# A graph layer's last 16 edge chunks reordered on chip, and the first 14 dense blocks started on a computed count

### What does this kernel compute?

```python
h = maximum(layernorm(x), 0)                      # x: 100000 x 128, float32
W = ssp(edge_attr @ W_f1 + b_f1) @ W_f2 + b_f2    # 25000 edges, 20 features each
W = W * edge_weight[:, None]                      # ssp(t) = softplus(t) - log 2
msg = (h @ W_in2f)[dst] * W
agg = segment_sum(msg, src, 100000)
out = x + ssp(agg @ W_o1 + b_o1) @ W_o2 + b_o2
```

### Which lines change?

Of the last 16 chunks (33 to 48) the 64 tiles of 128 edges are reordered. In each of these chunks the edges with `src` below 14 * 1024 take the first places and the others follow. The order is found by counting with TensorE, and a one-hot matrix product puts features, `src`, `dst` and weight (each split in three bf16 parts) in their places; the results are stored in the DRAM tensor `paid`, 16 stores of 80 x 512 bf16 with one clear after each. The first quarters of the 16 placed chunks become the new chunks 33 to 36, the second quarters 37 to 40, and so on, with which the loop goes on. If no placed chunk has more than 128 such edges, the first 14 blocks of `agg` are final after 37 chunks, and a computed count (`needed`) makes SyncE wait for 37 chunks instead of 49. SyncE then loads `agg` for 14 blocks, stores 12 and refills places of `x` before it waits for the last add. The bias of these 12 blocks is added by TensorE instead of GpSimd.

```diff
+NATURAL = 33
+PART = CHUNKS - NATURAL
+PTILES = PART * TPC
+LOW_BLOCKS = 14
+LOW_NODES = LOW_BLOCKS * ROWS
+LOW_CHUNKS = NATURAL + PART // TPC
+EARLY = LOW_BLOCKS - 2
+FIELDS = RBF + 3
+PAY = 80
+FBUFS = 4
+FLIGHTS = 20
+SCRATCH = 30
@@ queue of SyncE
+            for n in range(PART):
+                sp.wait_ge(paid_sb, n + 1)
+                sp.dma_start(paid[n, :, :], pay_out[n % 2][0:PAY, :]).then_inc(paid_out[n % 2], 16)
+                clear(n)
+            for k in range(2):
+                sp.wait_ge(paid_out[k], 16 * (PART // 2))
+            for j in range(TPC):
+                by_field = paid[:, 3 * RBF : 3 * FIELDS, j * P : (j + 1) * P]
+                sp.dma_start(met[j * PART : (j + 1) * PART, :].rearrange("n (r c) -> n r c", c=P), by_field).then_inc(s_met, 16)
...
+            sp.wait_ge(s_vals, 1)
+            sp.dma_start(src_padded[NATURAL:CHUNKS, :].rearrange("n (j c) -> (n j) c", c=P), src_moved).then_inc(s_moved, 16)
+            for n in range(PART, 3 * GROUP):
+                paced_clear(n)
...
+            for n in range(GROUP, 2 * GROUP):
+                next_src(n)
...
+            for n in range(4 * GROUP, CHUNKS):
+                next_src(n)
+                if n > NATURAL:
+                    load_feats(n - 1)
+            load_feats(CHUNKS - 1)
...
+                eager = max(0, min(m, EAGER) - 3)
+                return min(LATE, eager + max(0, m - EAGER) * (LATE - EAGER + 3) // (XSLOTS + LATE - EAGER - 14))
...
+            low_done = sp.value_load(needed[0:1, 0:1], min_val=16 * LOW_CHUNKS, max_val=16 * CHUNKS)
+            for j in range(TPC):
+                sp.wait_ge(scattered[j], low_done)
+            for m in range(ASLOTS):
+                load_agg(m, m)
+            for m in range(EARLY):
+                more_agg(min(m + ASLOTS + 1, LOW_BLOCKS))
+                store(m)
+                sent += 1
+                refill(refills(m))
+                if m % 2:
+                    load_x_over_rows(rows_left[0], rows_left[0] - len(x_more))
+                    rows_left.pop(0)
+            more_agg(LOW_BLOCKS)
+            for m in rows_left:
+                load_x_over_rows(m, m - len(x_more))
+            sp.wait_ge(agg_done, 1)
+            for m in range(EARLY, BLOCKS):
@@ queue of GpSimd
+                if t == SCRATCH * TPC:
+                    gp.wait_ge(cols_set, 1)
+                    gp.wait_ge(s_moved, 16)
...
-            for m in range(BLOCKS):
-                gp.wait_ge(x_in[m % XSLOTS], 16 * (m // XSLOTS + 1))
+            for m in range(EARLY, BLOCKS):
+                gp.wait_ge(x_in[m % FLIGHTS], 16 * (m // FLIGHTS + 1))
@@ queue of ScalarE
+            def cast_feats(n):
+                act.wait_ge(feat_in_dma[n % FBUFS], 16 * ((n - NATURAL) // FBUFS + 1))
+                act.wait_ge(a1_ps, n)
+                act.activation(feat_rows[0:PAY, :], feat_in_rows[n % FBUFS], ACT.Copy).then_inc(fT_sb, 1)
+            def cut_parts():
+                by_tile = feats[:, NATURAL:CHUNKS, :].rearrange("q n (i k) -> q (n i) k", k=RBF)
+                act.wait_ge(s_feat, 32)
+                act.activation(rest[:, :, 0:RBF], by_tile, ACT.Copy).then_inc(rest_set, 1)
+                for k in range(3):
+                    act.wait_ge(rest_set, 2 + k)
+                    act.activation(pay[:, :, k * RBF : (k + 1) * RBF], rest[:, :, 0:RBF], ACT.Copy).then_inc(part_cut, 1)
+                    act.activation(pay[:, :, fields_at(k)], rest[:, :, RBF:FIELDS], ACT.Copy).then_inc(part_cut, 1)
+            def evac_paid(n):
+                act.wait_ge(paid_ps, n + 1)
+                if n >= 2:
+                    act.wait_ge(paid_out[n % 2], 16 * (n // 2))
+                act.activation(pay_out[n % 2][0:PAY, :], bank[n % 2][0:PAY, :], ACT.Copy).then_inc(paid_sb, 1)
...
+            cut_parts()
+            for n in range(PART):
+                evac_paid(n)
@@ queue of TensorE
+                pe.matmul(ps_a1[:, :], w1_parts[:, :], feat_rows[:, :], start=True, stop=True).then_inc(a1_ps, 1)
...
+            pe.matmul(bank[6][:, 0:PTILES], tri, is_low, start=True, stop=True)
+            pe.matmul(bank[6][:, PTILES : 2 * PTILES], ones_bf[:, :], is_low, start=True, stop=True).then_inc(s_cum, 1)
+            for n in range(PART):
+                pe.wait_ge(placed, n + 1)
+                if n == 0:
+                    pe.wait_ge(part_cut, 7)
+                else:
+                    pe.wait_ge(paid_sb, n - 1)
+                for i in range(TPC):
+                    mm = pe.matmul(bank[n % 2][0:PAY, :], pay[:, n * TPC + i, :], place[n % 2][:, i, :], start=i == 0, stop=i == TPC - 1)
+                mm.then_inc(paid_ps, 1)
+            pe.wait_ge(paid_sb, PART)
+            pe.wait_ge(s_par, 16 * 11)
+            pe.wait_ge(s_init, 14)
             pe.wait_ge(s_prep, 6)
             transpose_feats(0)
             filter_1(0, first=True)
             step(0, first=True)
             step(1, second=True)
-            with pe.Fori(2, CHUNKS - 1) as n:
+            pe.wait_ge(s_vals, 1)
+            pe.wait_ge(onward_sb, 1)
+            for r in range(3):
+                tr = pe.transpose(ps_last[:, r * PTILES : (r + 1) * PTILES], vals[:, r * P : (r + 1) * P], ident[0:PTILES, 0:PTILES])
+            tr.then_inc(vals_ps, 1)
...
+                parts = bo2_parts[:, :, :].rearrange("p j d -> p (j d)") if biased_by_pe else None
+                rows_product(ps_o[u % RING], act2[u % RING], wo2, parts).then_inc(o_ps, 1)
@@ queue of VectorE
+                dve.tensor_scalar(by_chunk(is_low), quads(1), float(LOW_NODES + 1), None, ALU.is_lt).then_inc(s_lows, 1)
+                for k in range(3):
+                    op = dve.tensor_copy(by_field(k), quads(k))
+                op.then_inc(rest_set, 1)
+                dve.wait_ge(s_lows, 1)
+                dve.wait_ge(s_cum, 1)
...
+                own(dve.tensor_tensor(lows, b[:, :, 3], total[:, :, 3], ALU.add))
+                own(dve.tensor_tensor(cum, below, before, ALU.add))
+                own(dve.tensor_tensor(
+                    by_chunk(pos), lin.rearrange("p (a i) -> p a i", a=1).to_broadcast([P, PART, TPC]), by_chunk(cum), ALU.subtract
+                ))
+                own(dve.tensor_tensor(by_chunk(pos), by_chunk(pos), each(lows), ALU.add))
+                own(dve.tensor_tensor(cum, cum, pos, ALU.subtract))
+                own(dve.tensor_tensor(cum, cum, is_low, ALU.mult))
+                own(dve.tensor_tensor(pos, cum, pos, ALU.add))
+                width = PART
+                while width > 1:
+                    width //= 2
+                    own(dve.tensor_tensor(lows[:, 0:width], lows[:, 0:width], lows[:, width : 2 * width], ALU.max))
+                own(dve.tensor_scalar(lows[:, 0:1], lows[:, 0:1], float(P), float(16 * (CHUNKS - LOW_CHUNKS)), ALU.is_gt, ALU.mult))
+                dve.tensor_scalar(needed[:, :], lows[:, 0:1], float(16 * LOW_CHUNKS), None, ALU.add).then_inc(s_need, 1)
...
+            def take_part(k):
+                dve.wait_ge(part_cut, 2 * k + 3)
+                fields = rest[:, :, RBF:FIELDS]
+                dve.tensor_tensor(fields, fields, pay[:, :, fields_at(k)], ALU.subtract)
+                dve.tensor_tensor(rest[:, :, 0:RBF], rest[:, :, 0:RBF], pay[:, :, k * RBF : (k + 1) * RBF], ALU.subtract).then_inc(rest_set, 1)
+            def set_places(n):
+                if n >= 2:
+                    dve.wait_ge(paid_ps, n - 1)
+                for i in range(TPC):
+                    k = n * TPC + i
+                    op = dve.tensor_scalar(place[n % 2][:, i, :], iota_c, pos[:, k : k + 1], None, ALU.is_equal)
+                op.then_inc(placed, 1)
+            def join_vals():
+                dve.wait_ge(s_met, 64)
+                m = [met[:, k * 3 * P : (k + 1) * 3 * P] for k in range(3)]
+                own(dve.tensor_tensor(vals, m[0], m[1], ALU.add))
+                own(dve.tensor_tensor(vals, vals, m[2], ALU.add))
+                dve.tensor_copy(src_moved, vals[:, P : 2 * P]).then_inc(s_vals, 1)
...
+            find_places()
+            for k in range(2):
+                take_part(k)
+            for n in range(PART):
+                set_places(n)
+                if n % 2 and n // 2 < GROUP:
+                    stats_of(n // 2, n // 2, 0)
             for part in range(NEWTON + 1):
                 finish_stats(0, part)
             enter_group(0)
             for c in range(GROUP):
                 step(c, c, 0, first=c == 0)
+                if c == 0:
+                    join_vals()
+                elif c == 1:
+                    set_moved()
...
-                if k == 0:
-                    dve.wait_ge(biased, m + 1)
+                if k == 0 and m < EARLY:
+                    dve.wait_ge(x_in[m], 16)
+                elif k == 0:
+                    dve.wait_ge(biased, m - EARLY + 1)
```

(228 more changed lines are left out.)

43 lines of the change are left out of this document (29 added, 14 removed).

### What does the profiler show before the change?

How to read it: one execution, slowest core, us unless ns; L and a number is a source line. 1 busy time by engine, 2 the same in 40 slices (tenths; PEclk the granted TensorE clock), 3 DMA queues, 4 the chain that set the end, 5 groups by cost and what they waited for, 6 DMA issues and landing times.

```text
span 957.8 us, 17513 instructions
## 1 busy us (share of the span) xinstructions
PE 700.3 (73%) x5338; PEld 631.3 (66%) x5338; DVE 595.1 (62%) x1929; ACT 503.3 (53%) x981; POOL 721.4 (75%) x502
## 2 busy tenths in 40 slices
PE   0069999589799799799996000089788888888885
PEld 0058888578688688688885000088688777878885
DVE  4266787387587577677663000068778777787775
ACT  0045555446455455455652000078677777877874
POOL 6777777777788888888778788799999964455440
PEclk9999999989999899899999555589999999999998
DMA  6977789988344454444885954589999999999997
GB/s 160 374 311 277 269 301 344 405 314 310 72 68 57 61 65 69 59 60 66 203 235 103 317 78 57 79 311 411 419 418 419 419 419 419 420 419 420 419 420 292
DMA packets 94275, 247.60 MB, mean 259 GB/s; under 512 B 12908, under 2 KB 40639, under 8 KB 87956
## 3 DMA queue, kind: packets, MB, share of 16 engines
q1 hardware_dynamic: 59732, 221.44, 59.2%
q0 software_dynamic: 34496, 25.72, 18.4%
HBM read 131.32 MB, written 115.79 MB: 258 GB/s over the span
## 4 chain that ended last, share of the span: by engine, by line
POOL 34%; DMA 28%; PE 16%; issue 13%; ACT 3%; DVE 3%; SPq 1%; ACTq 0%; DVEq 0%; POOLq 0%
DMA agg_in_sb<-agg 23%; POOL agg L394 20%; POOL rows_io L382 14%; PE bank L528 5%; DMA agg<-rows_io,agg_idx 3%; PE bank L636 3%; PE bank L577 2%; PE bank L565 2%; PE bank L520 2%; PE ps_mask L528 1%; ACT work_sb L451 1%; DMA out_dram<-rows_io 1%; ACT work_sb L425 1%; ACT work_sb L429 1%; ACT act L496 1%
## 5 line engine op out<-in xcount | busy, mean ns | idle before, releaser
L394 POOL DMA_INDIRECT agg<-rows_io,agg_idx x196 | 304.6, 1554 | 64.8 <-issue 57.5
L862 DVE SCALAR_TENSOR_TENSOR act<-act,bank 128x512 f32<-128x512 f32 x196 | 134.9, 689 | 178.7 <-ACT act L496 173.2
L382 POOL DMA_INDIRECT rows_io<-in_x_dram,dst_idx x196 | 185.8, 948 | 61.8 <-issue 59.4
L636 PE MATMUL bank<-ident,agg_in_sb 128*128 128x128 f32 x784 | 121.9, 280 | 150.1 <-DMA agg_in_sb<-agg 150.1
L491 ACT ACTIVATE act<-bank,ln 128x512 f32<-128x512 f32 x196 | 134.7, 687 | 169.8 <-PE bank L636 165.4
L636 PEld LDWEIGHTS bank<-ident,agg_in_sb 128*128 128x128 f32 x784 | 90.9, 143 | 160.5 <-issue 109.6
L405 POOL TENSOR_TENSOR rows_io<-rows_io,bo_rows 128x1024 f32<-128x1024 f32 x64 | 149.5, 2372 | 59.6 <-DMA rows_io<-in_x_dram 57.2
L528 PE MATMUL bank<-wo,act 128*128 128x128 f32 x1176 | 156.3, 276 | 0.6 <-DVE act L862 0.6
L528 PEld LDWEIGHTS bank<-wo,act 128*128 128x128 f32 x1176 | 143.6, 193 | 1.3 <-DVE act L862 0.8
L496 ACT ACTIVATE act<-act,half 128x512 f32<-128x512 f32 x196 | 139.5, 712 | 0.0
L554 PE MATMUL bank<-work_sb 128*128 128x512 f32 (+3 forms) x392 | 115.9, 439 | 0.4 <-DVE work_sb L815 0.4
(11 more groups left out here) (99 smaller groups left out, 1086.3 us busy)
## 6 DMA issues: line engine op xcount, KB each, us to landing
agg<-agg_in_sb SPq DMA_DIRECT2D x49, 1024.0 KB
agg_in_sb<-agg SPq DMA_DIRECT2D x98, 512.0 KB, 14.9
rows_io<-in_x_dram SPq DMA_DIRECT2D x64, 512.0 KB, 13.5
out_dram<-rows_io SPq DMA_DIRECT2D x64, 512.0 KB, 14.2
edge_sb<-src_padded SPq DMA_DIRECT2D x49, 256.0 KB, 3.7
edge_sb<-in_x_dram SPq DMA_DIRECT2D x21, 512.0 KB, 13.6
out_dram<-edge_sb SPq DMA_DIRECT2D x20, 512.0 KB, 13.4
work_sb<-in_x_dram SPq DMA_DIRECT2D x10, 512.0 KB, 14.7
```

The costliest lines, as they stand in the source:

```text
L382: gp.indirect_dma_start(rows_io[:, t * D : (t + 1) * D], None, x[:, :], bass.IndirectOffsetOnAxis(dst_idx[:, t : t + 1], 0)).then_inc(gath ...
L394: gp.indirect_dma_start(agg[:, :], bass.IndirectOffsetOnAxis(agg_idx[:, t : t + 1], 0), rows_io[:, t * D : (t + 1) * D], None, compute_op= ...
L636: tr = pe.transpose(ps_z2[u % RING][:, j * P : (j + 1) * P], agg_in_sb[:, slot, at : at + D], ident[:, :])
L862: dve.scalar_tensor_tensor(act2[k][:, :], act2[k][:, :], LOG_CAP, ps_z2[k][:, :], ALU.min, ALU.max).then_inc(act2_sb, 1)
```

### How fast was the old version?

| what | us |
|---|---|
| median of 3 runs | 959.6 (957.39 to 960.69) |
| the profiled execution, its own time | 959.61 |
| its span in the profile | 957.8 |
| TensorE busy | 700.3 (73%) |
| GpSimd busy | 721.4 (75%) |
| VectorE busy | 595.1 (62%) |
| ScalarE busy | 503.3 (53%) |

### Faster or slower?

Faster: a run takes 1.6% less time than it did.

The changed kernel takes 943.45 us (median, 941.95 to 945.55) against 959.12 us before (median of four, 957.39 to 960.69): a ratio of 0.9839, 95% interval 0.981 to 0.9868. It is faster by 1.6%. The profiled execution spans 940.1 us, against 957.8.

A forecast was written before the change was run, and what follows sets the result against it. The prediction took the end to be bound by GpSimd's adds, then by dense-block bytes at 419 GB/s. It summed 960 - 42 (saved bytes) - 7 (TensorE not cold) + 24 (later adds) + 7 (stretched adds) = 942 us, range 922 to 966.

The forecast's parts named there:

- What bounds the end: End of the kernel: the adds issued by GpSimd run past 618.6 us, then dense blocks bound by bytes at 419 GB/s.
- The saved bytes, 42 us: Behind the last add: 34 transfers of 0.52 MB moved ahead of it take off 42 us at 419 GB/s.
- TensorE no longer cold, 7 us: Start of the dense phase: TensorE no longer starts it cold, perhaps 7 us more saved.
- The placing, 51 us, and the loop's start near 90 us: Preparation: stores wait behind 1 MB clears, placing takes about 51 us from about 30 us; loop starts near 90, not 53.
- The adds 24 us later: Start of the adds: they wait for the last clear, which waits for the delayed chunk loop; about 24 us later.
- The adds stretched by 7 us: During the adds: the transfers moved beside them stretch them by some 7 us.

### Why was the prediction right, and which of its terms was not?

The main cause: 34 transfers of 0.52 MB (14 loads of `agg`, 12 stores, 8 refills of `x`) run beside the last adds instead of behind them, in a stretch where the DMA engines had been half idle, and what follows the last add shrinks from 336.0 to 290.6 us; the preparation and the busier stretch push the end of the adds back from 622.0 to 649.5 us. 45.4 less 27.5 is 17.9 us, and the span fell from 957.8 to 940.1 us. With the dense stage made to wait for all adds and the rest left as it is, the kernel took 983.8 us: the early start is worth 40 us, and what makes it possible costs 25.

Point by point:

- **What bounds the end.** The prediction said adds first, then bytes at 419 GB/s with the DMA engines full. This held: the steady part of the dense stage still moves 419 GB/s. With 6 instead of 12 blocks finished early the kernel took 959.5 us, and behind the last add it moved 6.3 MB more in 18 us more, though `agg` was loaded and TensorE started as early as with 12.
- **The saved bytes, 42 us.** Right: the bytes behind the last add fell by 17.9 MB, which is 34 transfers, or 42.6 us at 419 GB/s.
- **TensorE no longer cold, 7 us.** This is the step that failed. The prediction let TensorE come to the dense phase at full clock, and gave no working for its 7 us. TensorE's last early product ends at 616.7 us, and then it stands idle for 36.20 us until `agg` of the next blocks arrives:

```profile
652.91 1.11 PE L826 MATMUL bank<-ident,agg_in_sb 128*128 128x128 f32 x4 [36.20 <-DMA agg_in_sb<-agg]
620.00:640.00 20.00, 0.00 (x0) 0.00 (x0) 0.00 (x0) 0.00 (x0) 15.84 (x11) 0.50 1.05 316
640.00:660.00 20.00, 7.09 (x47) 7.09 (x48) 3.01 (x5) 4.36 (x7) 16.77 (x10) 0.58 0.68 201
```

From 620 to 640 us it has no instruction and a granted clock of 0.50, the lower of its two levels (1.2 of 2.4 GHz), and its first four products take 1.11 us instead of 0.60: it starts cold again, as in the kernel before. Saved bytes explain 42.6 of the 45.4 us that the stretch behind the last add lost, so 2.8 us are left for all else. Some 1.9 of them, an estimate, are a fuller start: 339 GB/s in the first 28 us behind the adds instead of 311, 0.8 MB more. What fills it was not isolated.

- **The placing, 51 us, and the loop's start near 90 us.** The prediction let each store wait behind a 1 MB clear in SyncE's queue. Right in mechanism: the stores are sent from 40.7 to 88.0 us, half of them landing 6.1 us or more after their issue, and the loop starts at 93.05 us. With the 16 clears sent behind all the stores a store landed in 1.7 us (median), the loop started at 75.3 us and the kernel took 929.5 us. In size two errors cancel in part: the placing took 47 us and not 51, and its first store went out at 40.7 us, where the prediction began it about 30 us. By the Trainium skill's page "DMA: Bandwidth & Descriptors", section "Queues, rings and completion order", each DMA engine takes the descriptors of one queue in ring order; the trace agrees, with 6.1 against 1.7 us.
- **The adds 24 us later.** The prediction hung their start on the last clear, which the later chunk loop releases later. Right in mechanism, 3 us too much in size. The loop starts 40 us later, the last clear goes out 32.1 us later (266.45 instead of 234.31 us), and the adds start 5.85 us behind it. In the kernel before they started 16.8 us behind it, so 10.9 us were slack: 32.1 - 10.9 = 21.2 us. When three clears instead of two followed each chunk, GpSimd's wait of 14.27 us for the last clear was gone and the kernel took 932.6 us. What that could not give back is a delay that the prediction did not have: the gathers end 7 us later, at 258.0 instead of 250.8 us (next section but one). In the changed kernel this costs nothing, as GpSimd then waits for the clear; with the clears sent earlier it sets the start of the adds.
- **The adds stretched by 7 us.** Right: from first add to last landing it is 377.2 us against 370.9 before, and 370.1 us where nothing dense ran beside them. GpSimd stood 16.5 us waiting for landed adds instead of 6.7.

The sum came to 942 us and the median is 943.45. That they are so close is in part luck: the 4 us that the clock's term took off too much and the 3 us that the later start of the adds put on too much nearly cancelled.

### What carries over to other kernels?

When a stage is bound by bytes and the one ahead of it by an engine's issue, count the transfers that can move across the border and divide by the full rate: that gave 42.6 us where 45.4 were measured, and 15 us where 16 to 18 were lost when fewer were moved. Then ask what the preparation's small stores stand behind in their queue, and which far-off wait hangs on the loop that it delays; here either of two small changes to the order of the clears gave back 11 to 14 us, most of the same 14 us of waiting. An experiment that lengthens a wait also delays everything queued behind it: read what stands there before its time is taken for the price of the wait.

### What did the runs show of the hardware that was not expected?

Gathers that GpSimd issues take longer while VectorE runs certain operations. A gather is 0.94 us, but those that overlap the subtraction of two SBUF tiles (line 1091) took 2.02 and 2.21 us, the next one, beside the comparisons (line 1098), 2.07 us, and 15 more between 41 and 79 us, where the comparisons run, 1.04 to 1.28 us. From the timeline of the changed kernel:

```profile
31.17 1.49 DVE L1091 TENSOR_TENSOR rows_io<-rows_io 128x1280 f32<-128x1280 f32 x1
31.45 2.02 POOL L513 DMA_INDIRECT rows_io<-in_x_dram,dst_idx  x1 [0.31 <-issue]
...
34.84 1.48 DVE L1091 TENSOR_TENSOR rows_io<-rows_io 128x1280 f32<-128x1280 f32 x1
35.03 2.21 POOL L513 DMA_INDIRECT rows_io<-in_x_dram,dst_idx  x1 [0.30 <-issue]
36.24 3.25 DVE L1098 TENSOR_SCALAR rows_io<-rows_io 128x512 bf16<-128x512 f32 x8
...
37.54 2.07 POOL L513 DMA_INDIRECT rows_io<-in_x_dram,dst_idx  x1 [0.30 <-issue]
```

All 196 gathers together are busy 193.0 us instead of 185.8: these 7.2 us are the later end of the gathers. The Trainium skill's page "SBUF — State Buffer", section "SBUF: two separate sides", says that VectorE and GpSimd share a pair of SBUF ports by an exclusive lock, which VectorE takes in its two-port modes, and with two SBUF inputs against a GpSimd operation that reads SBUF. The overlap with the subtraction agrees with it, as that has two SBUF inputs and the gather reads its indices (`dst_idx`) from SBUF; but in the kernel with the clears behind the stores, three gathers overlap this subtraction and take 1.11, 1.10 and 2.21 us. Whether the comparisons run in a two-port mode the trace does not show. No run took these VectorE operations away, so the cause is read from the overlap and not isolated.

The adds proved hard to disturb: with the DMA engines' share at 1.04 instead of 0.56 for 94 us, all 196 of them took only 6 us longer, and 7 to 9 us longer in the two kernels with the earlier clears.
